# A fused decoder layer: the feed-forward's activations are turned by DMA transposes instead of TensorE transposes

## What was changed

The TensorE transposes of the rounded activations are gone. ScalarE rounds as before, then packs the low halves into a dense f16 tile (`xq_int`, `hq_int`, 1536 taken off in the same pass), and the queue of SyncE issues a DMA transpose from SBUF to SBUF: one for `xq_t` (128x512) and two for `hq_t` (128x1024 each). The second product moves to one step later (head `n-3`), the last norm to head `n-5`; `x2` and `o` get four buffers. The order of work on TensorE, ScalarE, VectorE, GpSimd and in the DMA queue is new, and the loop has one step more. `z_up` and `z_dn` are one tile with 20 columns per row, so GpSimd sums both in one instruction instead of two, twice per quarter of a head. The DMA queue's program is unrolled in full.

```diff
+    def stores(self):
+        v = 16 * (self.c // 4 + 1)
+        return v if self.r is None else self.r * (4 * UNROLL) + v
...
-    PLANE = 12
+    PLANE = 20
+    DN = 12
+    FAR = 4
...
-            FIRST = 6
-            LOOPS = (H - 2 - FIRST) // UNROLL
+            FIRST = 9
+            LOOPS = (H - 3 - FIRST) // UNROLL
...
-            for n in range(FIRST + LOOPS * UNROLL, H + 4):
+            for n in range(FIRST + LOOPS * UNROLL, H + 5):
...
@@ sync
+                def turn_xq(head):
+                    sp.wait_ge(xq_packed, head.count(1, 1))
+                    sp.dma_start_transpose(xq_t[:, :, :], xq_int[:, :]).then_inc(xq_turned, 16)
+                def turn_hq(head, k):
+                    sp.wait_ge(hq_packed, head.count(2, k + 1))
+                    sp.dma_start_transpose(hq_t[:, k * FC // 2:(k + 1) * FC // 2, :],
+                                           hq_int[:, k * F // 2:(k + 1) * F // 2]).then_inc(hq_turned[k], 16)
                 def body(n):
+                    h1, h3 = n.back(1), n.back(3)
+                    if n.c == 0:
+                        load_ctx(n.back(-2))
+                    if h3.exists():
+                        turn_hq(h3, 0)
+                    if n.back(-3).exists():
+                        load_ctx(n.back(-3))
                     if n.back(-2).exists():
-                        load_ctx(n.back(-2))
                         load_x1(n.back(-2))
+                    if h3.exists():
+                        turn_hq(h3, 1)
                     if n.exists():
                         load_residual(n)
                     if n.c >= 1 and n.back(-1).exists():
                         load_toep(n.back(-1))
-                    if n.back(3).exists():
-                        store(n.back(3))
-                steps(sp, body)
+                    if h1.exists():
+                        turn_xq(h1)
+                    if n.back(5).exists():
+                        store(n.back(5))
+                for n in range(H + 5):
+                    body(Head(n))
...
@@ tensor: body after the change (turn_hq and turn_xq of TensorE are gone)
                     if n.exists():
                         convolve(n, 0, [0])
+                        convolve(n, 1, [0])
                     if h2.exists():
                         ffn1(h2, 0)
                         ffn1(h2, 1)
-                    if n.back(-1).exists():
-                        turn_ctx(n.back(-1))
-                    if n.exists():
-                        convolve(n, 1, [0])
-                    if h2.exists():
-                        ffn1(h2, 2)
-                        ffn1(h2, 3)
                     if n.exists():
                         convolve(n, 1, [1])
                         convolve(n, 2, [0])
                     if h1.exists():
                         turn_back(h1)
                     if n.exists():
                         convolve(n, 2, [1, 2])
-                        convolve(n, 3, [0])
                     if h2.exists():
-                        turn_hq(h2, 0)
+                        ffn1(h2, 2)
+                        ffn1(h2, 3)
                     if n.exists():
-                        convolve(n, 3, [1])
-                    if h2.exists():
-                        turn_hq(h2, 1)
+                        convolve(n, 3, [0, 1, 2])
+                    if h3.exists():
+                        ffn2(h3, 0)
                     if n.back(-1).exists():
                         turn_x1(n.back(-1))
-                    if h2.exists():
-                        ffn2(h2, 0)
                     if n.exists():
-                        convolve(n, 3, [2, 3])
-                    if h1.exists():
-                        turn_xq(h1)
-                    if h2.exists():
-                        ffn2(h2, 1)
+                        convolve(n, 3, [3])
+                    if h3.exists():
+                        ffn2(h3, 1)
+                    if n.back(-2).exists():
+                        turn_ctx(n.back(-2))
...
@@ scalar
+                def pack_hq(head, k):
+                    act.wait_ge(hq_rounded, head.count(2, k + 1))
                     if head.c >= 1:
                         act.wait_ge(ff2_full, head.back(1).count(2, k + 1))
-                    nc.scalar.activation(hq_t[:, k * FC // 2:(k + 1) * FC // 2, :].rearrange("p f n -> p (f n)"), (hq_bank, ff_bank)[k][:, :].bitcast(F16),
-                                         ACT.Copy, bias=-HALF_ONE).then_inc(hq_t_done, 1)
+                    half = slice(k * F // 2, (k + 1) * F // 2)
+                    nc.scalar.activation(hq_int[:, half], hq_low[:, half], ACT.Copy, bias=-HALF_ONE).then_inc(hq_packed, 1)
...
+                def pack_xq(head):
+                    act.wait_ge(xq_done, head.count(1, 1))
                     if head.c >= 1:
                         act.wait_ge(ff1_full, head.back(1).count(4, 4))
-                    nc.scalar.activation(xq_t[:, :, :].rearrange("p c n -> p (c n)"), ctx_bank[:, :].bitcast(F16)[:, 0:D],
-                                         ACT.Copy, bias=-HALF_ONE).then_inc(xq_t_done, 1)
+                    nc.scalar.activation(xq_int[:, :], xq_low[:, :], ACT.Copy, bias=-HALF_ONE).then_inc(xq_packed, 1)
...
                     if n.exists():
                         copy_x1(n)
-                    if h2.exists():
-                        copy_xq(h2)
-                        gelu(h2, 0)
-                        gelu(h2, 1)
+                    if h3.exists():
+                        round_hq(h3, 0)
+                        pack_hq(h3, 0)
+                        round_hq(h3, 1)
                     if n.back(-1).exists():
                         copy_ctx(n.back(-1))
                     if h2.exists():
+                        gelu(h2, 0)
+                        gelu(h2, 1)
+                    if h3.exists():
+                        pack_hq(h3, 1)
+                    if h1.exists():
+                        norm_x2(h1)
+                    if h2.exists():
                         gelu(h2, 2)
-                        gelu(h2, 3)
                     if n.back(-2).exists():
                         reverse_ctx(n.back(-2))
                     if h2.exists():
-                        round_hq(h2)
-                    if h3.exists():
-                        norm_out(h3)
-                    if h2.exists():
-                        copy_hq(h2, 0)
-                    if h1.exists():
-                        norm_x2(h1)
-                    if h2.exists():
-                        copy_hq(h2, 1)
+                        gelu(h2, 3)
                     if h1.exists():
                         round_xq(h1)
+                        pack_xq(h1)
+                    if n.back(5).exists():
+                        norm_out(n.back(5))
...
@@ vector: body after the change
+                    if n.exists():
+                        times_q(n, 0)
                     if h2.exists():
                         max_of_g(h2, 0)
...
+                        times_q(n, 1)
                     if h1.exists():
                         attend(h1)
...
                     if h1.exists():
                         mean_of_att(h1)
+                    if h2.exists():
+                        max_of_g(h2, 1)
+                    if n.exists():
+                        times_q(n, 2)
+                    if h1.exists():
+                        measure_x2(h1)
+                    if h2.exists():
+                        max_of_g(h2, 2)
                     if n.back(-1).exists():
                         products(n.back(-1))
...
+                    if h2.exists():
+                        max_of_g(h2, 3)
+                        scale_of_g(h2)
...
+                        times_q_up(n, 3)
+                    if h4.exists():
+                        mean_of_out(h4)
+                    if n.exists():
+                        times_q_dn(n, 3)
+                    if h3.exists():
+                        finish(h3)
...
@@ gpsimd: add_up
-                    nc.gpsimd.tensor_tensor(up2[:, :, :], up[:, :, 0:W], up[:, :, W:2 * W], ALU.add).then_inc(up2_done, 1)
-                    nc.gpsimd.tensor_tensor(dn2[:, :, :], dn[:, :, 0:2 * HD], dn[:, :, 2 * HD:4 * HD], ALU.add).then_inc(dn2_done, 1)
...
+                    nc.gpsimd.tensor_tensor(sum2[:, :, :], z[:, b, :, 0:half], z[:, b, :, half:2 * half], ALU.add).then_inc(sum2_done, 1)
+                    pool.wait_ge(sum2_done, head.count(4, tb + 1))
+                    nc.gpsimd.tensor_tensor(sum1[:, :, :], sum2[:, :, 0:PLANE], sum2[:, :, PLANE:half], ALU.add).then_inc(sum1_done, 1)
```

More of the change, by code:

```diff
@@ L1181, in heads_block @@
         kv = [early["kv"], sb("kv", [P, LB * T, PAIRS])[:, :, :]]
[L1182 to L1187, removed]
+        z = sb("z", [P, 2, T, 4 * PLANE])
+        sum2 = sb("sum2", [P, T, 2 * PLANE])
+        sum1 = sb("sum1", [P, T, PLANE])
         att = sb("att", [P, 2, LB, T * HD])
-        x2 = sb("x2", [P, 2, D])
+        x2 = sb("x2", [P, FAR, D])
```

(126 more changed lines are left out.)

53 lines of the change are left out of this document (9 added, 44 removed).

## The computation

```python
x = layernorm(x + hyena(x, ...))              # (16, 256, 512)
x = layernorm(x + xattn(ctx, ctx, x, ssm_kernel, D, head_dim=8))
x = layernorm(x + ffn(x, w1, w2))

def xattn(k, v, q, ssm_kernel, D):            # 32 heads of 8 channels, length 512
    kv = einsum('bhil,bhjl->bijhl', k_, v_)   # k is v: 36 pairs per position
    y = causal_convolution(kv, ssm_kernel) + kv * D
    return einsum('bijhl,bhil->bjhl', y, q_)

def bitlinear(x, w):                          # x rounded to integers row by row
    scale = 127.0 / maximum(max(abs(x), axis=-1), EPS)
    x_quant = clip(round(x * scale), -128, 127) / scale
    w_quant = clip(round(w * rms), -1, 1) / rms
    return einsum('bsd,fd->bsf', x_quant, w_quant)

def ffn(x, w1, w2):                           # 512 -> 2048 -> 512
    return bitlinear(gelu(bitlinear(x, w1)), w2)
```

## Baseline

| | |
|---|---|
| time, median of 3 runs | 1097.61 us (1094.51 to 1099.31) |
| the profiled execution: its own time, its span | 1102.51 us, 1100.5 us |
| TensorE busy over the span | 1049.2 us, 95% |
| VectorE busy | 797.0 us, 72% |
| ScalarE busy | 599.4 us, 54% |
| GpSimd busy | 583.0 us, 53% |
| DMA, mean over the span | 112 GB/s |
| mean granted TensorE clock (share of full) | 0.983 |

### Its profile

One profiled execution on the slowest core, in us unless ns is written; L12 is line 12 of the kernel. 1 busy time (PEld: TensorE's weight loads), 2 busy tenths in 40 slices (PEclk: granted clock), 3 DMA queues, 4 the chain that ended last, 5 costly groups with the idle time before them and its releaser, 6 DMA issues.

```text
span 1100.5 us, 16875 instructions
## 1 busy us (share of the span) xinstructions
PE 1049.2 (95%) x5319; PEld 641.2 (58%) x5319; DVE 797.0 (72%) x1509; ACT 599.4 (54%) x728; POOL 583.0 (53%) x1142
## 2 busy tenths in 40 slices
PE   3899999998999999899999999999999999999985
PEld 2455544543554555467666666767666666766652
DVE  6967975784566567658787777878787787878762
ACT  4655543114565556136566665656566565656563
POOL 5320310230000014398878878787878878787870
PEclk8999999999999999899999999999999999999997
DMA  9224655454675885431213131221313131221100
GB/s 321 48 58 131 200 160 165 124 170 156 201 244 175 262 304 171 147 93 39 87 48 97 49 86 57 67 76 49 94 48 91 52 84 59 61 82 48 49 19 21
DMA packets 93224, 123.61 MB, mean 112 GB/s; under 512 B 14997, under 2 KB 47801, under 8 KB 91129
## 3 DMA queue, kind: packets, MB, share of 16 engines
q1 hardware_dynamic: 93176, 123.02, 36.6%
HBM read 89.29 MB, written 33.70 MB: 112 GB/s over the span
## 4 chain that ended last, share of the span: by engine, by line
PE 55%; ACT 1%; DVE 1%; POOL 1%; issue 0%; POOLq 0%; DVEq 0%
PE conv_bank L1372 28%; PE hq_bank L1406 10%; PE ff_bank L1434 5%; PE back_bank L1434 5%; PE back_bank L1355 1%; PE hq_bank L1399 1%; PE ff_bank L1399 1%; PE back_bank L1386 1%; PE ctx_bank L1345 1%; PE ctx_bank L1417 1%; ACT o L1532 0%; ACT hq_f L1508 0%; DVE z_up L1607 0%; POOL up L1743 0%; ACT hq_t L1514 0%
## 5 line engine op out<-in xcount | busy, mean ns | idle before, releaser
L837 DVE SCALAR_TENSOR_TENSOR conv_all<-u,taps,conv_all 128x1024 f32<-128x1024 f32 x92 | 122.4, 1331 | 91.6 <-ACT conv_all L708 89.8
L1372 PE MATMUL conv_bank<-block_diag 128*128 128x288 f32 x628 | 171.1, 413 | 2.0 <-DVE z_dn L1619 2.0
L1372 PE MATMUL conv_bank<-kv,block_diag 128*128 128x288 f32 x640 | 171.6, 408 | 0.0
L1743 POOL TENSOR_TENSOR up<-z_up 128x384 f32<-128x384 f32 x128 | 127.6, 997 | 23.8 <-DVE z_dn L1619 23.0
L1372 PEld LDWEIGHTS conv_bank<-block_diag 128*128 128x128 f32 x628 | 117.2, 193 | 33.2 <-DVE z_dn L1619 2.1
L1372 PEld LDWEIGHTS conv_bank<-kv,block_diag 128*128 128x128 f32 x640 | 117.9, 190 | 30.7 <-DVE z_dn L1619 0.3
L1674 DVE TENSOR_REDUCE g_max<-g 128x1 f32<-128x512 f32 x128 | 87.3, 684 | 54.7 <-ACT g L1547 54.6
L1406 PE MATMUL hq_bank<-x_lo,hq_t 128*128 128x512 f16 x512 | 125.4, 390 | 1.6 <-ACT hq_t L1514 1.6
L1607 DVE TENSOR_TENSOR z_up<-conv_bank,qx 128x512 f32<-128x512 f32 x128 | 87.7, 685 | 50.9 <-PE conv_bank L1372 44.6
L700 ACT ACTIVATE u<-slot_bank,bias,unscale 128x1024 f32<-128x1024 f32 x46 | 55.4, 1204 | 108.5 <-PE slot_bank L509 82.2
L546 PE MATMUL slot_bank<-wout_t,y 128*128 128x512 f32 x256 | 112.8, 594 | 0.0
(11 more groups left out here) (190 smaller groups left out, 1872.2 us busy)
## 6 DMA issues: line engine op xcount, KB each, us to landing
x_quad<-in_w SPq DMA_DIRECT2D x10, 1024.0 KB, 8.3
v_scratch<-conv_all SPq DMA_DIRECT2D x16, 512.0 KB, 3.4
c_scratch<-v_tok SPq DMA_DIRECT2D x8, 1024.0 KB, 5.3
y<-c_scratch SPq DMA_DIRECT2D x8, 1024.0 KB, 4.9
res<-in_x SPq DMA_DIRECT2D x32, 256.0 KB, 3.0
x_scratch<-res SPq DMA_DIRECT2D x32, 256.0 KB, 3.2
block_diag<-in_ctx SPq DMA_DIRECT2D x32, 256.0 KB, 3.4
block_diag<-ssm_scratch SPq DMA_DIRECT2D x32, 256.0 KB, 3.1
```

Of the source, the lines that this page charges most:

```text
L837: ins = nc.vector.scalar_tensor_tensor(out=acc, in0=(u_first[kind] if n < 3 else u)[:, t0 + tap:t0 + tap + T // 2, :].rearrange("p t b -> ...
L1372: last = nc.tensor.matmul(view(conv_bank[tb % 2][:, hh, :], 0, (ROW64, T // 2), (1, PAIRS)), toep[:, head.buf, (tb - sb_) * P:(tb - sb_ + ...
L1743: nc.gpsimd.tensor_tensor(up2[:, :, :], up[:, :, 0:W], up[:, :, W:2 * W], ALU.add).then_inc(up2_done, 1)
```

## Expected

The prediction took TensorE to bound the heads, busy for all of 660 to 1020 us. Sum: 1097.6 - 36 (transposes) + 4 (new waits) + 6 (drain) = 1071.6, about 1072 us; range 1053 to 1118 us.

## Measured

Change in run time: -3.2%.

| | before | after |
|---|---|---|
| time, median | 1097.70 us (1094.51 to 1099.31) | 1062.97 us (1060.44 to 1063.69) |
| span of the profiled execution | 1100.5 us | 1061.9 us |
| start of the heads' first transposes on TensorE | 462.48 us | 459.93 us |
| from there to the end | 638.0 us | 602.0 us |
| one settled head | 19.10 us | 17.92 us |

The changed kernel is faster: ratio 0.9683, 95% interval 0.9656 to 0.9710. The stage ahead of the heads is the same program in both (in the trace before, the hyena layer's last product runs to 455.9 us, not to 400). Over the six traces of this study the heads' first transposes start between 456.36 and 462.48 us, so two traces are compared from the start of the heads, where the difference is 36.0 us; the medians differ by 34.7 us.

What follows compares the result with a forecast made beforehand.

Steps and rivals of the forecast that it cites:

- The main cause: TensorE in the heads: 20 transposes per head removed, 1.12 us less per head, period 17.98 us.
- The transfers stay hidden: DMA queue in the heads: three transfers off the path; tightest has about 5 us, plain 256 KB load takes 3.4 us.
- The forecast's rival: DMA transposes far slower than plain loads, over 20 us per head: 1135 us; slower by over 0.5% given chance 0.21.
- the drain, put at +6 us: Last head: one transfer waited for before each product, about 2 x 3.4 less transposes saved, plus longer step order: +6 us.
- The allowance of 4 us for new waits: Heads stage: VectorE fills 83% of the new period, so the order has less room: +4 us.
- The forecast's 36 us: All 32 heads: the shorter TensorE period gives 36 us less if nothing else binds.
- The two allowances that were not needed: Added to the forecast time: 4 us for new waits over the stage and 6 us for the drain.

## Review

### Why the prediction was right in its direction, and where its sum was off

The forecast was 1072 us, faster; the kernel takes 1062.97 us, 34.7 us less than before and 9 us below the forecast.

**The main cause: 20 transposes per head left TensorE, which sets the time of the heads.** Before the change TensorE was busy in every microsecond of the settled heads, and eight of its f16 transposes held it for 0.45 us, start to start. The forecast took 1.12 us per head for 20 of them; the period fell by 1.18 us, from 19.10 to 17.92. With 20 bare transposes put back into the changed kernel the period was 19.04 us, and the time came back to 1093.64 us beside 1100.16 for the kernel before on that chip. So 1.12 of the 1.18 us are the transposes and 0.06 is left for the rest of the change, the new order of TensorE's work among it. Reading them start to start mattered: their busy times add up to 0.61 + 0.61 + 0.39 = 1.6 us per head, which would have promised 51 us.

**The transfers stay hidden, as forecast, but because of the new order.** The forecast gave the first product's transfer about 5 us of room and priced it by a plain load at 3.4 us. The room is 6.35 us (issued at 805.04, read at 811.39), the tile lands in 2.4 us and has 3.95 us to spare; the halves of the second product's tile land in 3.1 us with 9.2 and 7.1 us to spare. The Trainium skill says, in "Advanced Engine Details and Errata", section "X-Bar Transpose (TRN2)", that transpose DMAs are as fast as regular DMAs. For the time to landing the trace agrees: 3.1 us for a transpose of 256 KB beside 3.7 us for a plain load of 256 KB in the same stretch; for the time that the DMA engines spend per byte it does not, as the last section works out. With every transpose issued twice the period was still 17.92 us. What the forecast did not see is how much hangs on the order. With DMA transposes in the old order TensorE waited 1.28 to 1.46 us in each settled head for the first half and 6.0 and 7.4 us for the last two tiles of the drain, and the kernel took 1112.70 us, 1.2% slower than before. That run put the whole old order back, so no run shows the second product's move to the next step alone; but by the rows of the changed kernel this head's second product one step earlier would have started at 804.15, before its tile was even issued at 809.76. The forecast's rival, transfers so slow that they cost 1135 us, was of this kind, but it needed over 20 us of transfers per head. In the old order one transfer of 3.1 us on the path was enough to lose the gain.

**The step that failed: the drain, put at +6 us.** From the last convolution block (what follows it starts at 1060.05 before and 1021.49 after) to the end of the span it is 40.4 us in both. The transfers are indeed exposed there. The chain that ended last, after (start us, us, what):

```profile
1033.70 2.38 DMA xq_t<-xq_int
...
1036.13 1.89 PE ff_bank L1442 x4
1038.02 1.49 PE back_bank L1442 x4
...
1043.66 1.16 ACT hq_f L1507
1044.87 0.94 issue
1045.81 1.14 ACT hq_f L1507
1046.97 1.06 ACT hq_int L1515
1048.05 4.81 DMA hq_t<-hq_int
...
1052.91 1.91 PE hq_bank L1421 x8
```

They hold 2.38 + 4.81 = 7.2 us of the chain, about the 2 x 3.4 us that the forecast gave. But the forecast took only little off for what they replace, and nothing for the clock. Counted from the last head's turn of its attention (1066.66 before, 1026.81 after), the first product starts 10.68 us later before and 9.32 us after, transfer included: before, that head's norm, rounding and transposes stood in line behind the previous head's feed-forward, whose second product took for its first half 3.59 us at a granted clock of 0.50 instead of 1.9 us at full clock. From the start of the rounding to the end of the last product it is 1093.49 - 1083.19 = 10.3 us before and 1054.81 - 1043.66 = 11.15 us after. Before, the last head's turn of its attention, the previous head's half product and the last product in the timeline:

```profile
1066.66 0.63 PE L1386 MATMUL back_bank<-ident,att 128*128 128x128 f32 x4 [0.87 <-POOL att L1756]
...
1071.70 3.59 PE L1406 MATMUL hq_bank<-x_lo,hq_t 128*128 128x512 f16 x8 [0.58 <-ACT hq_t L1514]
...
1087.05 6.44 PE L1406 MATMUL hq_bank<-x_lo,hq_t 128*128 128x512 f16 x16 [0.99 <-ACT hq_t L1514]
```

After, that turn, 16 matmuls of the second product in a row at the full clock, and the last product:

```profile
1026.81 0.66 PE L1412 MATMUL back_bank<-ident,att 128*128 128x128 f32 x4 [1.70 <-POOL att L1751]
...
1029.12 3.62 PE L1421 MATMUL hq_bank<-x_lo,hq_t 128*128 128x512 f16 x16
...
1049.04 3.31 PE L1421 MATMUL hq_bank<-x_lo,hq_t 128*128 128x512 f16 x8 [2.82 <-DMA hq_t<-hq_int]
...
1052.91 1.90 PE L1421 MATMUL hq_bank<-x_lo,hq_t 128*128 128x512 f16 x8 [0.56 <-DMA hq_t<-hq_int]
```

Before, the 16 matmuls of the last product ran in one piece at a granted clock of 0.56, 6.44 us; at the full clock they would take 3.62. After, the first half, also at 0.55, runs beside the second half's transfer, and the second half at the full clock, 1.90 us. From the last head's turn of its attention to the end the drain is 1.25 us longer (33.84 to 35.09), with a mean granted clock of 0.73 before and 0.87 after. An estimate from these rows: the lower clock put up to 1.7 + 2.8 = 4.5 us on the chain before, and about 1.6 after (the first product's eight matmuls took 1.89 + 1.49 = 3.4 us there instead of 1.7). So up to 2.9 us of the miss is luck: stretches at the lower clock that cost less after the change, for which the forecast had no term. Where they fall is not fixed either: with GpSimd's sums split again that product ran at full clock, and the same part took 33.39 us.

**A term that was missing: the ramp.** The second product now starts one step later, so its two halves of 1.73 us each are gone from the time before the third head's turn of its attention. From the first head's turn to the third's it takes 31.57 us instead of 35.33, which is 3.8 us less; with GpSimd's sums split again it was 32.51 us, so about 0.9 of this is their merge. That product comes back in the drain, where TensorE has gaps. Ramp and drain together gained about 2.5 us instead of costing 6.

**The allowance of 4 us for new waits was not used.** TensorE has no gap from 660 to 980 us, though VectorE rose to 84%; with GpSimd driven up to 88% there was none either.

The sum after the fact, in the traces from the start of the heads: 27 settled periods x 1.18 = 31.9 us, and 4.1 us from ramp, drain and the two periods after the settled ones (1.2 and 0.5 us), together 36.0 us. The forecast's 36 us (32 x 1.12) came near that by luck, by two misses that cancel: too many heads at full price, and no gain at the ends. The two allowances that were not needed, 10 us, are the miss of 9 us, but for the 1.3 us by which the traces and the medians differ.

### What to carry to other kernels

Where TensorE is busy without a gap, transposes moved from it to the DMA give back their start-to-start time times the settled steps, provided that the transfer lands before its first reader: compare the time from the packed tile to the reader with the time to landing, and if it is short, move the reader one step later (the same transfers gave 3.2% less time in the new order as a whole and 1.2% more in the old). Work that moves one step later in a pipeline leaves the ramp and fills gaps of the drain, so ramp and drain are to be priced from their own chains, with what a new wait replaces taken off.

### What the runs showed of the hardware

A DMA transpose costs more of the DMA engines than its bytes suggest. Per head the plain transfers move 5 x 256 KB and the transposes 640 KB. The DMA share went from 0.23 of 19.10 us to 0.46 of 17.92 us, 4.4 to 8.2 us: 3.8 us for 640 KB against 4.4 us for 1280 KB, about 1.7 times as much per byte. With every transpose issued twice the share was 0.65, 11.6 us: 3.4 us for another 640 KB, about 1.5 times. The plain transfers go between the device's memory and SBUF and the transposes from SBUF to SBUF, so this compares the transfers as this kernel has them. The packets under 512 bytes went from 14997 to 99988. In the queue a transpose takes 1.21 us to issue for 128x512 and 1.25 us for 128x1024, hardly more for twice the blocks, while a plain transfer takes about 0.6 us. In the Trainium skill, "VectorE: DVE Perf Modes", section "The three transpose paths", a 128x128 block of bf16 takes 390 ns on TensorE and 1309 ns through the DMA. Here 20 blocks of 128x128 f16 in a row take TensorE 1.11 us from start to start, 0.056 us each, and eight blocks land through the DMA in 3.1 us, 0.39 us each: by these rows the price of a block alone is no measure of either path.

The lower of TensorE's two clock levels (1.2 GHz) costs in the drain. The 16 matmuls of the last product before took 6.44 us, 0.40 us each, where 16 in a row at the full level (2.4 GHz) took 3.62 us, 0.23 us each. The granted clock between 1087 and 1094 us was 0.59, after TensorE had idled 3.3, 0.4 and 1.0 us with short transposes between. After the change it was 0.57 between 1049 and 1053 us, following a wait of 2.8 us for `hq_t`.
